# The second product of a dense three-product layer, written as three passes over rounded halves

## The edit

The second product becomes three float32r passes as well. The weight W2 is split once into a rounded copy and a remainder (one ScalarE copy, one VectorE subtraction); the hidden tile of every unit is split likewise (one ScalarE copy, one VectorE subtraction in each unit). In round q TensorE now issues the first product of unit q, the third of unit q-3 and the second of unit q-1. Buffer waits are restated accordingly. The wait of ScalarE for a constant of the next step's normalisation moves from the start of that step to the instruction that reads the constant, and GpSimd's filling of the padded buffer, which now holds the rounded W2, waits for the last second product.

```diff
+            m.second, m.second_rest = spare[:, E * C:2 * E * C], spare_r[:, E * C:2 * E * C]
+            m.second_round = xpad_r[:].rearrange("p a b c -> p (a b c)")[:, 0:E * C]
+            m.second_high, m.second_low = (w.rearrange("p (e h) -> p e h", e=E) for w in (m.second_round, m.second_rest))
...
             nc.scalar.copy(quad9_r[:].rearrange("p u q -> p (u q)"), m.w_first).then_inc(t_.w_round.sem, 1)
+            if m.kind == "dense":
+                nc.scalar.copy(m.second_round, m.second).then_inc(t_.w_round.sem, 1)
             x_high_act(act, m, 0)
             x_high_act(act, m, 1)
...
         def dense_pe(pe, m):
             norm_done(pe, m.s)
-            for q in range(NCH * E + 2):
+            for q in range(NCH * E + 3):
                 if q < NCH * E:
                     pe.wait_ge(hid_ready, m.g0 + q + 1 + BANKS - CREDIT)
                     first_product(pe, m, q, ps[q % 2][:])
-                if 1 <= q <= NCH * E:
-                    r = q - 1
-                    pe.wait_ge(hid_ready, m.g0 + r + 1 + BANKS)
-                    pe.wait_ge(m.act2, r + 1)
-                    nc.tensor.matmul(ps[2 + r % 2][:], m.w[1][:, r % E, :], hid[:, r % 2, 0, :], start=True, stop=True).then_inc(m.hidden2, 1)
-                if q >= 2:
-                    r = q - 2
+                if q >= 3:
+                    r = q - 3
                     pe.wait_ge(m.act2, r + 1 + CREDIT)
                     pe.wait_ge(gate_scaled, m.q0 + r + 1)
                     nc.tensor.matmul(ps[6 + r % 2][:], m.w[2][:, r % E, :], hid[:, r % 2, 1, :], start=True, stop=True).then_inc(y_ready, 1)
+                if 1 <= q <= NCH * E:
+                    r, e = q - 1, (q - 1) % E
+                    pe.wait_ge(*m.h_rest.at(r + 1))
+                    pe.wait_ge(m.act2, r + 1)
+                    nc.tensor.matmul(ps[2 + r % 2][:], m.second_high[:, e, :], hid_r[:, r % 2, 2, :], start=True, stop=False)
+                    nc.tensor.matmul(ps[2 + r % 2][:], m.second_low[:, e, :], hid_r[:, r % 2, 2, :], start=False, stop=False)
+                    nc.tensor.matmul(ps[2 + r % 2][:], m.second_high[:, e, :], hid_r[:, r % 2, 0, :], start=False, stop=True).then_inc(m.hidden2, 1)
...
         def dense_act(act, m):
...
                     act.wait_ge(hidden_ready, m.g0 + q + 1)
-                    act.wait_ge(m.act2, q + 1)
+                    if q >= 2:
+                        act.wait_ge(m.hidden2, q - 1)
                     nc.scalar.activation(hid[:, q % 2, 0], ps[q % 2][:], ACT.Relu, bias=m.bn_bias[:, 0, e:e + 1], scale=m.bn_scale[:, 0, e:e + 1]).then_inc(hid_ready, 1)
+                    act.wait_ge(hid_ready, m.g0 + q + 1 + BANKS)
+                    nc.scalar.copy(hid_r[:, q % 2, 2], hid[:, q % 2, 0]).then_inc(m.h_round.sem, 1)
                 if q:
                     r, e = q - 1, (q - 1) % E
                     act.wait_ge(m.hidden2, r + 1)
-                    act.wait_ge(gate_scaled, m.q0 + r + 1)
+                    if r >= 2:
+                        act.wait_ge(y_ready, m.q0 + r - 1)
                     nc.scalar.activation(hid[:, r % 2, 1], ps[2 + r % 2][:], ACT.Relu, bias=m.bn_bias[:, 1, e:e + 1], scale=m.bn_scale[:, 1, e:e + 1]).then_inc(m.act2, 1)
...
         def dense_dve(dve, m):
             halves_dve(dve, m)
-            for q in range(NCH * E):
-                scale_dve(dve, m, q)
-                if q:
-                    add_dve(dve, m, q - 1)
+            dve.wait_ge(*t_.w_round.at(m.nd + 2))
+            nc.vector.tensor_tensor(m.second_rest, m.second, m.second_round.bitcast(F32), ALU.subtract)
+            for q in range(NCH * E + 3):
+                if q >= 3:
+                    scale_dve(dve, m, q - 3)
+                if q >= 4:
+                    add_dve(dve, m, q - 4)
+                if q < NCH * E:
+                    dve.wait_ge(*m.h_round.at(q + 1))
+                    nc.vector.tensor_tensor(hid_r[:, q % 2, 0], hid[:, q % 2, 0], hid_r[:, q % 2, 2].bitcast(F32), ALU.subtract).then_inc(m.h_rest.sem, 1)
                 if q % E == 4 and E < q < (NCH - 1) * E:
                     x_rest_dve(dve, m, q // E + 1)
...
             def length_exp(i):
                 nr = silu[:, i % 2]
                 act.wait_ge(c6.len_log, i + 1)
+                act.wait_ge(c6.ones, 1)
                 nc.scalar.activation(nr, nr, ACT.Exp, scale=-0.5, bias=c6.raised[:, 0:1]).then_inc(c6.len_ready, 1)
 
             nc.scalar.preload_act_table_set(LN_EXP)
-            act.wait_ge(c6.ones, 1)
             square_act(act, 6, 0)
...
                     if 4 in range(first, last):
-                        x_ready(pool, 5, NCH - 1)
+                        pool.wait_ge(layer[5].hidden2, NCH * E)
                     fill_pool(pool, v, lambda i: pool.wait_ge(c6.unit, i + 1))
```

More of the change, by code:

```diff
@@ L1417, in metaformer @@
         t_.paired = Signal(v0.conv_used, CREDIT + NCH)
+        layer[5].h_round, layer[5].h_rest = Signal(layer[5].bn_std, 1), Signal(layer[5].feat_ready, 1)
         t_.w_round, t_.x_round, t_.x_rest = Signal(g.slide0, 1), Signal(g.slide_set, 1), Signal(g.perb_sb, 1)
```

## The computation

```
def _L2_ffn_ref(x, Wr, br, W1, b1, g1, be1, m1, v1, W2, b2, g2, be2, m2, v2, Wo, bo):
    feat = jnp.mean(x, axis=0)
    w = jax.nn.softmax(feat @ Wr + br, axis=-1)
    h = jnp.einsum('bfd,edh->bfeh', x, W1) + b1
    h = jax.nn.relu(_bn(h, g1, be1, m1, v1))
    h = jnp.einsum('bfeh,ehk->bfek', h, W2) + b2
    h = jax.nn.relu(_bn(h, g2, be2, m2, v2))
    y = jnp.einsum('bfeh,ehd->bfed', h, Wo) + bo
    return jnp.einsum('bfed,fe->bfd', y, w)
...
t = _to_tokens(x)
t = t + _L2_ffn_ref(_ln_t(t), L2_ffn_Wr, L2_ffn_br, ...)
x = _from_tokens(t, x)
x = x + _L3_conv_ref(_ln_c(x), ...)
```

## The kernel as it stood

| what | value |
|---|---|
| time, median of 3 executions | 1462.39 us (1461.63 to 1468.63) |
| the profiled execution | 1467.34 us, its span 1465.5 us |
| TensorE matmul busy, over the span | 78% |
| VectorE / ScalarE busy, over the span | 56% / 49% |
| stretch 955 to 1100 us, inside the layer: TensorE busy | 145.00 of 145.00 us |
| the same stretch: ScalarE / VectorE busy | 97.23 / 83.91 us |
| the same stretch: granted TensorE clock | 1.00 |

### One profiled run, no edit

How to read it: one execution, slowest core, us unless ns; L and a number is a source line. 1 busy time by engine, 2 the same in 40 slices (tenths; PEclk the granted TensorE clock), 3 DMA queues, 4 the chain that set the end, 5 groups by cost and what they waited for, 6 DMA issues and landing times. The chain is left out here.

```text
span 1465.5 us, 19423 instructions
## 1 busy us (share of the span) xinstructions
PE 1136.0 (78%) x5427; PEld 742.8 (51%) x5427; DVE 823.5 (56%) x1982; ACT 725.2 (49%) x1555; POOL 595.1 (41%) x605
## 2 busy tenths in 40 slices
PE   7466667655574999977589988699996886899993
PEld 2354455444443877653345535355552445576662
DVE  2797776778757322227668845555566227443333
ACT  5454433333354444437344466666667255455453
POOL 4777777777501777761000000100001000677773
PEclk9688777866676999998789999799999897899996
DMA  7778778769602111127498600020001102111115
GB/s 212 221 231 279 233 242 277 225 208 293 188 8 61 53 49 51 50 76 210 129 170 166 128 1 0 25 92 0 1 1 72 58 1 58 44 50 51 52 49 176
DMA packets 118069, 164.61 MB, mean 112 GB/s; under 512 B 23764, under 2 KB 81256, under 8 KB 117485
## 3 DMA queue, kind: packets, MB, share of 16 engines
q0 software_dynamic: 32128, 93.24, 20.6%
q1 hardware_dynamic: 85551, 69.60, 17.9%
q10 hardware_dynamic: 288, 0.52, 0.1%
HBM read 143.68 MB, written 20.54 MB: 112 GB/s over the span
## 5 line engine op out<-in xcount | busy, mean ns | idle before, releaser
L2402 POOL DMA_INDIRECT arena<-quad_table,index x256 | 251.1, 981 | 88.1 <-issue 74.3
L2128 DVE SCALAR_TENSOR_TENSOR spare<-arena,corner,spare 128x128 f32<-128x128 f32 x768 | 225.8, 348 | 74.7 <-ACT spare L1681 67.7
L993 POOL DMA_INDIRECT arena<-x_rows,sparse_index x142 | 137.7, 969 | 228.7 <-DVE sparse_index L849 186.0
L869 PE MATMUL bank<-wbig,arena 128*128 x426 | 171.3, 512 | 0.0
L998 POOL DMA_INDIRECT y_rows<-scaled,sparse_index x142 | 143.3, 1009 | 48.8 <-issue 38.9
L1577 PE MATMUL bank<-hid,deform_w 128*128 128x128 f32 x558 | 111.5, 383 | 42.9 <-ACT hid L1691 42.9
L1681 ACT ACTIVATE spare<-arena,corner 128x128 f32<-128x128 f32 x256 | 85.2, 394 | 114.3 <-DMA arena<-quad_table,index 92.0
L886 PE MATMUL bank<-wbig,hid 128*128 (+1 forms) x994 | 134.9, 276 | 0.0
L1571 PE MATMUL bank<-ident,spare 128*128 128x128 f32 x279 | 56.2, 331 | 96.9 <-DVE spare L2128 96.5
L1577 PEld LDWEIGHTS bank<-hid,deform_w 128*128 128x128 f32 x558 | 104.0, 288 | 53.2 <-ACT hid L1691 53.2
L886 PEld LDWEIGHTS bank<-wbig,hid 128*128 128x128 f32 (+1 forms) x994 | 122.7, 192 | 0.2 <-issue 0.2
(11 more groups left out here) (337 smaller groups left out, 2237.9 us busy)
## 6 DMA issues: line engine op xcount, KB each, us to landing
arena<-gates_dram SPq DMA_DIRECT2D x5, 2048.0 KB, 14.1
arena<-gates_dram SPq DMA_DIRECT2D x5, 1280.0 KB, 13.6
wbig<-_L_conv_embedding_inputs SPq DMA_DIRECT2D x16, 392.0 KB, 6.4
quad_table<-rowmaj SPq DMA_DIRECT2D x16, 256.0 KB, 4.6
arena<-quad_table,index POOLq DMA_INDIRECT x256, 3.8
x_rows<-rowmaj SPq DMA_DIRECT2D x16, 256.0 KB, 2.4
xpad<-y_rows SPq DMA_DIRECT2D x16, 256.0 KB, 3.4
flat<-y_rows SPq DMA_DIRECT2D x16, 256.0 KB, 3.8
```

Of the source, the lines that this page charges most:

```text
L869: mm = nc.tensor.matmul(ps[1 + 2 * part + j % 2][:, 0:wide], t_.x[:, j % 2], wbig[:, at], start=True, stop=True)
L993: nc.gpsimd.indirect_dma_start(out=t_.xin[:, j % GATHER_RING], out_offset=None, in_=m.x_rows, in_offset=row).then_inc(t_.gathered[j % GATH ...
L2128: ins = nc.vector.scalar_tensor_tensor(dst, src, w, dst, ALU.mult, ALU.add)
L2402: nc.gpsimd.indirect_dma_start(out=quads(u, k), out_offset=None, in_=d.table[t // IT], in_offset=row).then_inc(d.gathered[u][k // 3], 16)
```

## Measured

Run time stayed within half a per cent, down by 0.4%.

The kernel now takes 1458.77 us (median of 18 executions) against 1464.64 us for the kernel before, timed beside it. The ratio is 0.996, with a 95% interval of 0.9947 to 0.9974, which is 3.8 to 7.8 us less.

What follows compares the result with a forecast made beforehand. TensorE bounds the layer, with VectorE's loop of waits perhaps taking over after the change. Terms: -7.7 (units) + 2.1 (input remainders) + 1.5 (filling) + 0.4 (draining) - 2.0 (constant) = -5.7 us, so 1457 us, range 1450 to 1465.

Steps and rivals of the forecast that it cites:

- TensorE's work: In the layer, three passes of 0.70 us replace a 0.85 us float32 product: 2.25 us a unit instead of 2.40.
- VectorE's loop: Scaling, addition, remainder after a third product: about 2.3 us, plus 2.25 us of TensorE work; two units 4.55 us, 2.28 each.
- The number of units: In the layer, the shorter unit counted over 64 units, giving back 7.7 us.
- Input remainders: Six on VectorE, which has little slack: about 0.35 us each, 2.1 us in all.
- Filling: At the layer's start, the longer pipeline, W2's cast ahead of the first product and the first remainder's wait cost about 1.5 us.
- Draining: At the layer's end, emptying the longer pipeline costs 0.4 us.
- The constant: At the next step ScalarE no longer waits 2.5 us behind VectorE's queue; about 2 us of it should shorten the chain.
- The way to slower: In the layer, ScalarE's three instructions and VectorE's loop overlap too little: 2.50 us a unit, 1470 us; slower by over 0.5%: 0.14.

## Review

### Why the prediction was right, and two of its terms were not

The main cause: the second product as three float32r passes takes TensorE 0.70 us instead of 0.85 us, and since TensorE set the unit before (2.40 us), units fell to 2.30 us on average, 5.83 us over 59 units in the traces. Filling and draining a longer pipeline gave 2.73 us back, and a wait of ScalarE moved out of the next step's start brought 1.79 us. Together 4.9 us in the traces, 5.9 us (3.8 to 7.8) in the timed executions, where 5.7 us had been forecast, 1457 us against 1458.77 us measured. Both parts were also run alone: the passes and the later third product without the moved wait for the constant took 3.25 us less over the same stretches (ratio to the kernel before 0.9967, 0.9948 to 0.9985), and the moved wait without the passes shortened the next step's start by the same 1.79 us.

- **TensorE's work.** Forecast: with 0.70 us of passes in place of a float32 product of 0.85 us, TensorE's work falls from 2.40 to 2.25 us a unit. This was right: with TensorE's wait for VectorE's remainder moved to the only pass that reads it, all units took 2.253 us. Three passes save 0.15 us, less than a fifth of the product. The Trainium skill's page "FP8 and Floating Point Precision", section "TensorE Precision Notes", counts four passes through the array for true float32. This trace agrees roughly, as 0.85 us is 3.7 float32r passes of 0.23 us.
- **VectorE's loop.** Forecast: from the end of a third product over scaling, addition and remainder to the next second product that can use it takes 2.3 us, TensorE has 2.25 us of other work there, so two units take 4.55 us, 2.28 each. The trace shows 2.25 and 2.31 us by turns, 4.57 us for two. The loop is the right one, but the closeness is partly luck. The rows that were named (0.22 us, then 0.75, 0.69 and 0.69 us) add up to 2.35 us, or 2.05 us with 0.1 us of overlap at each instruction, and not to 2.3 us; the trace has 2.21 us. And TensorE takes 2.36 us for its part, 0.11 us more, because the pass behind a waiting one starts late. The two errors nearly cancel. That VectorE and not the nearly full ScalarE is the limit was shown by the same run, in which the wait for the remainder was moved: with 0.46 us more time for the remainder and ScalarE left alone, the units fell by 2.82 us in all.
- **The number of units.** The forecast gave all 64 units the new length, 7.7 us in all. The stretch in the traces has 59, which give about 6.7 us without the input remainders. What the other five save (0.12 us each) lies inside the measured filling and draining, so in the forecast's own terms those two cost up to 0.6 us more than the figures below.
- **Input remainders.** In six units VectorE also makes the remainder of the input of a coming chunk. This term was mis-sized: 2.1 us for six, 0.35 us each. They cost about 0.9 us, 0.15 us each (2.46 us in place of 2.31 us in six units). The forecast set VectorE's 2.13 us, added up without overlap, against 2.25 us and so saw little slack. In the trace VectorE's instructions start 0.60 to 0.67 us apart. Below, the third product ahead started at 1017.13, so the scaling could have started at about 1018.19 (0.85 and 0.21 us later); the input remainder (L649) put it off to 1018.34, by 0.15 us. With the remainder awaited only at its pass, the same six units take 2.25 us.

```profile
1017.14 0.69 DVE L1201 TENSOR_TENSOR hid_r<-hid,hid_r 128x512 fp32r<-128x512 f32 x1
...
1017.74 0.69 DVE L649 TENSOR_TENSOR flat_r<-flat,hid_r 128x512 fp32r<-128x512 f32 x1
...
1018.34 0.74 DVE L690 SCALAR_TENSOR_TENSOR scaled<-bank,moe_bo,arena 128x512 f32<-128x512 f32 x1
```

- **Filling.** Forecast 1.5 us for the cast of W2 ahead of the first product and the wait for the first remainder; the stretch got 1.42 us longer. The two reasons hold: from the gates to the first product it is 4.33 us instead of 4.00 us (943.88 to 948.21, before 945.38 to 949.38), and from there to the first second product 3.92 us instead of 2.70 us (to 952.13, before to 952.08), together 1.55 us more. From there to the fifth unit the changed kernel needs 6.99 us against 7.12 us, although a third product less stands there and its second products are shorter. The forecast left out that TensorE's clock is at its lower level there, and longer than before (last section).
- **Draining.** This term was mis-sized too: 0.4 us forecast, 1.31 us measured. One more third product stands behind the last first product (0.85 us), and the last second product then waits for VectorE's loop at its full length, as there is no first product left to fill the time. The rows of the kernel after show it: addition, then remainder, then the last second product. The third product that starts at 1096.92 is done at about 1097.77, so the last second product comes 0.66 us late (0.49 us by the modelled end). Two runs bear this out: with the third product one unit earlier the drain takes 0.68 us less, and with the remainder awaited at its pass 0.47 us less.

```profile
1096.92 1.02 PE L1161 MATMUL bank<-hid,spare 128*128 128x512 f32 x2
1097.09 0.68 DVE L698 TENSOR_TENSOR xT<-xT,scaled 128x512 f32<-128x512 f32 x1
...
1097.69 0.69 DVE L1201 TENSOR_TENSOR hid_r<-hid,hid_r 128x512 fp32r<-128x512 f32 x1
...
1098.43 0.50 PE L1166 MATMUL bank<-hid_r,xpad_r 128*128 128x512 f32 x1 [0.49 <-DVE hid_r L1201]
```

- **The constant.** ScalarE waited 2.5 us for a constant at the start of the next step. Forecast: about 2 us of it would shorten the chain, as other engines would set the rest. Measured 1.79 us, with the whole change as with this part alone.
- **The way to slower did not come.** The rival forecast had ScalarE's three instructions and VectorE's loop overlap too little, for 2.50 us a unit. Where ScalarE does not wait, its three start 0.70, 0.81 and 0.52 us apart, 2.03 us in all, so they overlap and fit into 2.25 us.

The wrong sizes pull in opposite directions (input remainders 1.2 us too much and draining 0.9 us too little, and 7.7 us instead of 6.7 us for the units), so it is partly luck that the sum came out close. The forecast also did not say how much the later third product carries: with the third product put back to one unit earlier, and VectorE's order with it, the same passes gave nothing (ratio to the kernel before 0.9999, 0.9983 to 1.0015; 2.404 us a unit), as cast and subtraction then stood on TensorE's path. The later third product with the float32 second product was not run; but the 2.40 us before are the three products' own 0.85, 0.85 and 0.70 us without a gap, so the order alone had no gap to close there.

### What to carry to other kernels

Before a product is split into cheaper passes, add up the new work in its operand's path (here activation, cast and subtraction, 2.41 us from the first product to the second) and check that the order of the products leaves TensorE that much other work: with the early third product it had 2.25 us between the two (a second, a third and a first product), with the late one 3.10 us (one more third product). Moving that product a unit later decided here between 5.8 us and nothing in the units. Wait for each operand at the pass that reads it: the wait for the remainder ahead of all three passes cost 2.8 us that one moved wait gave back. A wait for a constant at the head of a step can hold it back by the tail of another engine's queue (1.79 us here) and belongs at its use.

### What the hardware showed

- A float32r pass of 512 columns with fresh weights takes 0.23 us in a stream (2.253 us a unit less 0.85 us for the float32 product, over six passes). The Trainium skill's page "TensorE: Matmul & The Clock Gate", section "Back-to-back issue gap", gives about 216 ns for a single gap at the full clock and about 131 ns for each matmul of a sustained stream with weight loads, both at 512 columns. The trace is near the first and far from the second, and the measurement decides.
- After a wait the next pass starts 0.34 us behind the waiting one (1011.06 to 1011.40) and not 0.23 us. So a stall costs TensorE about 0.11 us on top of the time by which it outlasts the product before. This is what made the early third product dearer than reckoned. Where the waiting weight load starts 0.10 us ahead of that product's end, as at 1013.31 (the product from 1012.56 ends at about 1013.41), nothing is lost and the unit takes 2.25 us.
- At the layer's start the granted clock is 0.56 over the first stretch, 0.67 before. Both kernels begin the layer at half speed (0.50, 1.2 of 2.4 GHz), with passes 0.43 us apart. In the kernel before, whose first pass starts at 949.38 us and whose rows show no pause of TensorE behind it, the clock is 0.50 up to 954.4 us and 1.00 from 955.0 us. In the changed kernel the first pass starts at 948.21 us, TensorE pauses for 1.02 us ahead of the first second product, and the clock is 0.50 up to 957.0 us and 1.00 from 957.4 us:

```profile
952.13 0.80 PE L1166 MATMUL bank<-hid_r,xpad_r 128*128 128x512 f32 x1 [1.02 <-DVE hid_r L1201]
...
956.56 0.63 PE L619 MATMUL bank<-hid_r,spare_r 128*128 128x512 f32 x1
...
956.99 0.51 PE L620 MATMUL bank<-flat_r,quad_r 128*128 128x512 f32 x1
```

Whether the pause is what delays the rise was not tried, nor how much of the 1.42 us of filling a shorter pause would give back.
